# Softmax of 16-head attention: the maximum as bias of four exponentials per unit

## The diff under test

In layer 0 GpSimd's subtraction of the maximum is gone, in layer 4 DVE's. DVE multiplies the four maxima of a unit by -0.25 into a new tile `low`. ScalarE takes four exponentials of 128x128 per unit, each with the -0.25 x maximum of its head as bias per partition; in layer 4 they read the scores' bank directly, and the scores of later pairs then wait for the exponentials instead of the subtraction. ScalarE also waits for the ring slot's transpose.

```diff
@@ -425,7 +425,7 @@
     LAST = UNITS + 8 + 2
     with ExitStack() as stack:
         s = core.signals(stack, *LN_SIGNALS, "v_zero", "staged", "staged_taken", "ctxT_even_in", "ctxT_odd_in", "bk_masked", "scores_ready",
-                         "masked", "max_ready", "shifted", "exped", "probs_turned", "probsT_ready", "mixed",
+                         "masked", "max_ready", "shift_ready", "exped", "probs_turned", "probsT_ready", "mixed",
                          "sums_inverse", "oT_ready", "out_ready", "y_biased", "x_added")
         norm = Norm(core, stack, s, turn=False, ahead=True)
 
@@ -435,6 +435,7 @@
         xnT, qT, kT = sb("xnT", [P, KC, GT]), sb("qT", [P, 2, KC, GT]), sb("kT_by_parity", [P, 2, KC, 2, GT])
         v = sb("v_padded", [P, 2, GB, 2, 8, 32])
         sm, pT, mx = sb("probs", [P, RING, BANK]), sb("probsT", [P, 4, BANK]), sb("max", [P, RING, 4])
+        low = sb("max_shift", [P, RING, 4])
         rsum, oT = sb("sums_inverse_t", [P, 2, P]), sb("oT", [P, 2, D])
         if cross:
             ctxT = sb("ctxT", [P, 2, KC, GT])
@@ -485,7 +486,7 @@
                     if pair % 8 == 0:
                         pe.wait_ge(s.staged_taken, PREP * (g + 1))
                     if pair >= 2:
-                        pe.wait_ge(s.masked, 2 * pair - 2)
+                        pe.wait_ge(s.exped if cross else s.masked, 2 * pair - 2)
                     for c in range(KC):
                         for r in rows:
                             p = slice(32 * r, 32 * r + 32)
@@ -575,15 +576,13 @@
                         dve.wait_ge(s.probs_turned, u - RING + 1)
                     if cross:
                         dve.tensor_reduce(mx[:, k, :], heads(b[:, :]), AX_X, ALU.max).then_inc(s.max_ready, 1)
-                        dve.wait_ge(s.max_ready, u + 1)
-                        dve.tensor_tensor(heads(sm[:, k, :]), heads(b[:, :]),
-                                          mx[:, k, :].unsqueeze(2).broadcast_to([P, 4, P]), ALU.subtract).then_inc(
-                            s.masked, 1)
                     else:
                         dve.tensor_tensor(heads(sm[:, k, :]), heads(b[:, :]),
                                           C["causal"].unsqueeze(1).broadcast_to([P, 4, P]), ALU.add).then_inc(s.masked, 1)
                         dve.wait_ge(s.masked, u + 1)
                         dve.tensor_reduce(mx[:, k, :], heads(sm[:, k, :]), AX_X, ALU.max).then_inc(s.max_ready, 1)
+                    dve.wait_ge(s.max_ready, u + 1)
+                    dve.tensor_scalar(low[:, k, :], mx[:, k, :], -0.25, None, ALU.mult).then_inc(s.shift_ready, 1)
 
                 def finish(m):
                     n, b = m // 2, m % 2
@@ -622,13 +621,6 @@
             @block.gpsimd
             def _(pool):
                 pool.memset(v[:, :, :, :, :, :], 0.0).then_inc(s.v_zero, 1)
-                if not cross:
-                    for u in range(UNITS):
-                        k = u % RING
-                        pool.wait_ge(s.max_ready, u + 1)
-                        pool.tensor_tensor(heads(sm[:, k, :]), heads(sm[:, k, :]),
-                                           mx[:, k, :].unsqueeze(2).broadcast_to([P, 4, P]), ALU.subtract).then_inc(
-                            s.shifted, 1)
 
             @block.scalar
             def _(act):
@@ -665,8 +657,15 @@
                         last.then_inc(s.staged_taken, 1)
 
                 def exp(u):
-                    act.wait_ge(s.masked if cross else s.shifted, u + 1)
-                    act.activation(sm[:, u % RING, :], sm[:, u % RING, :], ACT.Exp, scale=0.25).then_inc(s.exped, 1)
+                    k = u % RING
+                    act.wait_ge(s.shift_ready, u + 1)
+                    if u >= RING:
+                        act.wait_ge(s.probs_turned, u - RING + 1)
+                    for i in range(4):
+                        o = slice(i * P, (i + 1) * P)
+                        last = act.activation(sm[:, k, o], core.bank[u % 4][:, o] if cross else sm[:, k, o], ACT.Exp,
+                                              bias=low[:, k, i:i + 1], scale=0.25)
+                    last.then_inc(s.exped, 1)
 
                 def turned(u):
                     act.wait_ge(s.probs_turned, u + 1)
```

## What the kernel has to compute

```python
# layer 0
q, k, v = split(x @ w_qkv)                     # 16 heads of 16
scores = einsum('bqhd,bkhd->bhqk', q / 4, k)
scores = where(causal_mask, scores, NEG)
out = einsum('bhqk,bkhd->bqhd', softmax(scores, -1), v) @ w_out
...
# layer 4
Q, K, V = x @ Wq.T + bq, ctx @ Wk.T + bk, ctx @ Wv.T + bv
attn = softmax(einsum('bhsd,bhtd->bhst', Q, K) / 4, -1)
out = einsum('bhst,bhtd->bhsd', attn, V) @ Wo.T + bo
```

## Where the time went without the edit

| what | time |
|---|---|
| median of three runs | 4616.33 us |
| profiled execution | 4620.55 us |
| its span | 4618.8 us |
| 30 to 230 us (layer 0): busy PE, DVE, ACT, POOL | 170.30, 137.26, 102.00, 66.63 us |
| 818 to 1032 us (layer 4): busy PE, DVE, ACT, POOL | 179.56, 149.38, 101.62, 0.00 us |
| granted TensorE clock in these two stretches | 0.92, 0.91 |
| ScalarE's copy of T to SBUF, 128x512, in layer 0 | 575 ns |

### Its profile

How to read it: one execution, slowest core, us unless ns; L and a number is a source line. 1 busy time by engine, 2 the same in 40 slices (tenths; PEclk the granted TensorE clock), 3 DMA queues, 4 the chain that set the end, 5 groups by cost and what they waited for, 6 DMA issues and landing times. The chain is left out here.

```text
span 4618.8 us, 88681 instructions
## 1 busy us (share of the span) xinstructions
PE 3680.3 (80%) x37028; PEld 2373.6 (51%) x37028; DVE 2652.9 (57%) x5282; ACT 1704.4 (37%) x2916; POOL 871.2 (19%) x791
## 2 busy tenths in 40 slices
PE   7867877877887777598888888888887587878887
PEld 4533444453455443355565566566565354545555
DVE  5766755673355455513665565665565576766754
ACT  4433333442233333123343343343343344444432
POOL 2300000000144433000212212122121032332310
PEclk9967888988988877798988988988998698989988
DMA  1000000100100000101000000000001100000000
GB/s 58 2 31 12 0 12 0 38 21 21 55 0 0 13 14 0 65 0 42 3 2 3 3 2 3 3 2 3 3 2 60 45 1 0 0 0 0 0 0 18
DMA packets 15590, 62.08 MB, mean 13 GB/s; under 512 B 544, under 2 KB 11296, under 8 KB 13600
## 3 DMA queue, kind: packets, MB, share of 16 engines
q1 hardware_dynamic: 15264, 57.40, 3.3%
HBM read 55.30 MB, written 2.10 MB: 12 GB/s over the span
## 5 line engine op out<-in xcount | busy, mean ns | idle before, releaser
L2905 PE MATMUL bank<-l_xnT,weights_odd 128*128 128x512 f32 x512 | 249.2, 635 | 15.8 <-ACT l_qk_heads L3029 8.5
L2990 POOL TENSOR_TENSOR l_halves_swapped<-l_halves_swapped,constants 128x512 f32<-128x512 f32 x128 | 147.7, 1154 | 398.6 <-ACT l_halves_swapped L3022 398.6
L2677 ACT COPY l_off_diag_y_then_z<-bank 128x512 f32<-128x512 f32 x80 | 46.9, 586 | 373.3 <-PE bank L2410 309.2
L2905 PEld LDWEIGHTS bank<-l_xnT,weights_odd 128*128 128x128 f32 x512 | 100.4, 203 | 138.5 <-issue 106.3
L2578 DVE TENSOR_TENSOR l_invT_blocks<-l_invT_blocks,bank 128x512 f32<-128x512 f32 x64 | 44.0, 688 | 216.7 <-PE bank L2421 216.7
L2282 DVE SCALAR_TENSOR_TENSOR l_q_heads<-l_conv_in,weights_odd,l_q_heads 128x512 f32<-128x512 f32 x204 | 164.2, 805 | 7.2
L2202 PE MATMUL bank<-l_xnT,weights_odd 128*128 128x512 f32 x288 | 156.3, 653 | 0.0
L2508 PE MATMUL bank<-weights_odd,weights_even 128*128 128x256 f32 x512 | 148.3, 446 | 7.4 <-ACT weights_even L2723 6.2
L2421 PE MATMUL bank<-l_invT_blocks,l_off_diag_y_then_z 32*32 32x32 f32 x8192 | 96.8, 196 | 61.9 <-issue 61.7
L2421 PEld LDWEIGHTS bank<-l_invT_blocks,l_off_diag_y_then_z 32*32 32x32 f32 x8192 | 83.3, 108 | 122.1 <-issue 80.5
L2655 POOL TENSOR_TENSOR l_aT_then_gated<-l_mix_then_o,weights_even 128x512 f32<-128x512 f32 x64 | 83.2, 1310 | 331.1 <-DVE l_mix_then_o L2594 331.1
(11 more groups left out here) (490 smaller groups left out, 9469.9 us busy)
## 6 DMA issues: line engine op xcount, KB each, us to landing
weights_odd<-in_weights_dram SPq DMA_DIRECT2D x1, 7314.0 KB, 20.4
weights_odd<-in_weights_dram SPq DMA_DIRECT2D x1, 7248.5 KB, 20.3
weights_even<-in_weights_dram SPq DMA_DIRECT2D x1, 4618.0 KB, 14.3
weights_even<-in_weights_dram SPq DMA_DIRECT2D x1, 4608.0 KB, 14.0
weights_odd<-in_ctx_dram SPq DMA_DIRECT2D x2, 2048.0 KB, 11.9
weights_even<-in_weights_dram SPq DMA_DIRECT2D x1, 3468.0 KB, 10.9
weights_even<-in_weights_dram SPq DMA_DIRECT2D x1, 3072.0 KB, 10.3
weights_odd<-in_weights_dram SPq DMA_DIRECT2D x1, 2132.0 KB, 7.9
```

Of the source, the lines that this page charges most:

```text
L2905: last = pe.matmul(out, a, b, start=(k == 0), stop=(k == KC - 1))
L2990: pool.tensor_tensor(by_seq(sw[:, n % 2, :]), by_seq(sw[:, n % 2, :]), table("rope128_sin"), ALU.mult).then_inc(s.rot_sin, 1)
```

## Expected

It took the path from scores to copy to set each unit's change, mostly hidden because TensorE is busy about 85% of the time. With +8 us in layer 0 and +3 us in layer 4 it predicted 4627 us, range 4598 to 4655.

## On the chip

Change in run time: -0.39%.

The change makes the kernel faster by 0.4%: 4602.26 us median (4588.86 to 4612.67) against 4623.2 us, ratio 0.9961 with a 95% interval of 0.9951 to 0.9971 (18.1 us between the means, 20.9 us between the medians of 14 runs each). The forecast was slower, 4627 us.

What follows compares the result with a forecast made beforehand.

Steps and rivals of the forecast that it cites:

- Four short exponentials cost 0.95 us more per unit than one long one: ScalarE, both 16-head layers: four exponentials of 0.39 us, 1.58 us per unit against 0.63, add 61 us of ScalarE per layer.
- The path from scores to copy becomes longer: Per unit, pass removed, DVE operation and exponentials added: layer 0 +0.14 us (9 us over 64 units), layer 4 +0.49 us (31 us).
- Only a part of the path's change shows: Both 16-head layers: TensorE is busy about 85% of the stretch, so +8 us in layer 0 and +3 us in layer 4.
- DVE's freed time in layer 4 and the longer ScalarE work offset each other: Layer 4: DVE gets back about 30 us against 31 us of longer path; only a part of either shows.
- The small rest of +3 us: Layer 4: what remains of the longer path after DVE's freed time, forecast as +3 us.
- ScalarE's longer stretch makes TensorE wait more for the copy: Both layers: ScalarE rises to about 163 us and delays copies; TensorE's largest wait, 22.2 us in layer 0, is for that copy.
- The opposite case: Four activations overlap to about 1.2 us, freed GpSimd hop and DVE time win, run ends near 4598 us; faster given 0.28.
- Only the two attention layers change: Whole kernel: the change acts in the two 16-head layers, some 200 and 214 us of the run.

## Looking back

### Why the prediction was wrong

The prediction was a time of 4627 us, 11 us slower than before; the kernel became 0.39% faster (0.29 to 0.49%), some 18 us. The time fell inside the range of 4598 to 4655 us but on the other side of the time before.

**Main cause.** About half of the gain has nothing to do with softmax. The change adds 64 DVE instructions to layer 0, and that moves all later DVE code. At three turns of layer 11's loop the kernel before let DVE start its next pass 2.85 to 2.92 us after ScalarE, with two or three packets on the instruction queue around each turn; after the change DVE starts 0.16 to 0.18 us after ScalarE, and nothing is transferred there. That is 8.1 us of the 9.4 us by which layers 10 and 11 fell, from 1048.0 to 1038.6 us. That the 64 instructions do it is shown by the kernel before with 64 small DVE operations of no use added to layer 0: its layers 10 and 11 took 1038.4 us, and the whole kernel was 0.25% faster (0.11 to 0.38%). A GpSimd program as long as before's, put into the kernel after, left them at 1038.9 us.

How the moved code acts is inferred and not shown. The instruction queue moved 21 packets in layers 10 and 11 in each of the three traces in which they took 1048 us, and 6 or 7 in each of the five in which they took 1038 to 1041 us; the profile does not say which engine this queue serves. The Trainium skill, "Runtime: NRT & Kernel Launch", section "Instruction fetch mechanics", says that a taken branch to code outside the small window of loaded instruction blocks stalls the engine for a transfer. The trace agrees in that the late start comes at a loop's turn, with 3 packets on the instruction queue in the stretch of 16 us around one such turn and none after the change. In the same section the Trainium skill puts a block at 16 KiB; here 81 packets carried 0.66 MB, some 8 KB each, and no run shows how many packets make a block. 128 DVE instructions more, in the kernel with four exponentials and the pass kept, were as slow as none more; 64 were fast.

**The rest** is mostly layer 0: 221.2, 220.9 and 219.9 us in the three traces with its code as before, 214.3, 210.3 and 211.8 us in the three with its code as after; 6.9 us between the traces before and after the change, 8.5 us between the means of three. Less than half of the 6.9 us is waiting that TensorE was spared: it was not busy for 39.1 us before and 36.1 us after (38.9 to 39.6 and 36.1 to 37.1 us over the six traces). The other 3.9 us are its busy time for the same 1760 matmuls, 182.1 to 178.2 us, at a granted clock over the layer of 0.93 before and 0.95 after (0.97 in the other two traces with the new code). From 152 to 172 us the granted clock averaged 0.83 in all three traces with the old code and 1.00, full speed, in all three with the new. Why it stayed higher is not shown.

Without layers 10 and 11 the forecast would still have had the sign wrong: it put +8 us on layer 0 and +3 us on layer 4, and they measured 6.9 and 0.1 us less.

The steps of the prediction, one by one:

- *Four short exponentials cost 0.95 us more per unit than one long one: 1.58 us, four times 0.39, in place of 0.63.* This is the step that failed. The length of one was right, 392 ns, but they do not run end to end: in layer 0 four span 1.28 us, and the copy behind them starts 1.18 us after the first, against 0.53 us behind the long one, so the term is 0.65 us. In layer 4, where they read the scores' bank, the copy in one unit starts 1.01 us after the first, against 0.53 us before, and the term is 0.48 us. ScalarE's busy time rose by 38.5 us in layer 0 and 30.8 us in layer 4, and not by 61 us in each.
- *The path from scores to copy becomes longer, by 0.14 us per unit in layer 0 and 0.49 us in layer 4.* This hung on the same term. With 0.65 us in its place the sum for layer 0 is shorter by 0.16 us per unit, and one unit of each trace, from the start of the maximum to the start of the copy, took 2.37 us before and 2.11 us after. With 0.48 us the sum for layer 4 is longer by 0.02 us, and the layer took 220.2 us before and 220.1 us after.
- *Only a part of the path's change shows, because TensorE is busy most of the time.* Right, and now with a size: with one long exponential per unit in place of the four, the maximum not taken off, ScalarE was busy 38.6 and 31.9 us less than after the change, and layer 0 became 8.4 us and layer 4 7.5 us shorter, about a fifth.
- *DVE's freed time in layer 4 and the longer ScalarE work offset each other.* Right that they cancel, but each is worth far less than the 61 us of exponentials that were forecast: with the pass kept and four exponentials layer 4 took 235.9 us, with one exponential and no pass 212.6 us, before and after the change 220.2 and 220.1 us, so 7.5 to 15.8 us each way. The small rest of +3 us was not there.
- *ScalarE's longer stretch makes TensorE wait more for the copy.* Right as a mechanism: 29.7 us in layer 0 with four exponentials and the pass, 22.2 us before, 17.8 us after, 11.1 us with one exponential and no pass. The pass's removal is worth more there than the split costs: layer 0 became 13.5 to 15.3 us shorter by the one and 6.6 to 8.4 us longer by the other.
- *The opposite case: the four overlap to about 1.2 us and the run ends near 4598 us.* The mechanism came true to the tenth of a microsecond, but it pays only for some 7 us in layer 0. That the time came within 5 us of 4598 us is luck, by layers 10 and 11.
- *Only the two attention layers change.* Assumed without being said, and wrong by 9.4 us.

What stays open: layer 9, with the same code in every kernel, took between 1416.3 and 1443.0 us in the eight traces, in no order that follows the change; the 3.8 us by which the trace after is shorter there are not put down to it. Most of the longest one's 19.7 us over the trace before is TensorE's busy time for the same matmuls (1204.0 against 1186.4 us), at a granted clock of 0.88 against 0.89.

### What to carry to other kernels

Price several short instructions in place of a long one by the distance from the first one's start to the next instruction's start, not by the sum of their durations: here 1.18 us and not 1.57 us. An edit that adds or drops unrolled instructions moves the code of every later loop on that engine; compare the parts of the run that the edit does not touch before reading the total, and repeat the old kernel with that many instructions of no use. Split a layer's gain into TensorE's busy time for the same matmuls and the rest, so that the clock's share is not taken for waiting that was spared. When two halves of a change cancel, as in layer 4, run each half alone.

### What the hardware showed that was not expected

- 64 DVE instructions of 59 ns, 1.2 us busy in all and placed in an idle stretch, made a 4617 us kernel 11.7 us faster at the median; 9.6 us show in layers 10 and 11 (1048.0 us in the trace before, 1038.4 us in this one), where nothing of the code was changed.
- Four activations in a row on ScalarE overlapped: by an estimate from their span they start 0.30 us apart ((1.28 - 0.39) / 3), for a duration of 0.39 us.
- One exponential that read the scores' bank directly was hardly shorter than one from SBUF, 386 against 392 ns, but four in a row were: 64 units took 73.9 us of ScalarE against 81.8 us, 1.15 against 1.28 us each.
